# Middle attention rounds of TensorE, ScalarE and VectorE: three register loops replaced by written-out rounds

### What is the reference?

```python
x = x + 0.5 * ffn(layernorm(x))      # routed experts (8, top 2) and a shared MLP
x = x + attn(layernorm(x))
x = x + 0.5 * ffn(layernorm(x))

def attn(x, Wq, bq, Wk, bk, Wv, bv, Wo, bo):      # 16 heads of 128, d_model 256, t = 256
    q = (x @ Wq + bq).reshape(b, h, t, dh)        # heads are laid along the tokens here
    k = (x @ Wk + bk).reshape(b, t, h, dh).transpose(0, 2, 3, 1)
    v = (x @ Wv + bv).reshape(b, t, h, dh).transpose(0, 2, 1, 3)
    logits = einsum("bhtd,bhds->bhts", q, k) / sqrt(dh)
    weights = softmax(logits + causal_mask)
    out = einsum("bhts,bhsd->bhtd", weights, v)
    return out.transpose(0, 2, 1, 3).reshape(b, t, h * dh) @ Wo + bo
```

### Which lines change?

On each of the three engines, the loop with a register over rounds 1 to 6 becomes a Python loop, so that each of these rounds is written out with constants. The loops of GpSimd (over groups and pairs) and of SyncE stay.

```diff
         round(0, True, False)
         act.nop().then_inc(s_left, 1)
-        with act.Fori(1, NR - 1) as d:
+        for d in range(1, NR - 1):
             round(d, False, False)
         round(NR - 1, False, True)
...
         round(0, True, False)
         dve.nop().then_inc(s_left, 1)
-        with dve.Fori(1, NR - 1) as d:
+        for d in range(1, NR - 1):
             round(d, False, False)
         round(NR - 1, False, True)
...
         round(0, True, False)
         pe.nop().then_inc(s_left, 1)
-        with pe.Fori(1, NR - 1) as d:
+        for d in range(1, NR - 1):
             round(d, False, False)
         round(NR - 1, False, True)
```

### What does the profiler show before the change?

How to read it: one execution, slowest core, us unless ns; L and a number is a source line. 1 busy time by engine, 2 the same in 40 slices (tenths; PEclk the granted TensorE clock), 3 DMA queues, 4 the chain that set the end, 5 groups by cost and what they waited for, 6 DMA issues and landing times.

```text
span 1022.7 us, 22124 instructions
## 1 busy us (share of the span) xinstructions
PE 974.3 (95%) x6759; PEld 895.7 (88%) x6759; DVE 680.2 (67%) x1969; ACT 602.3 (59%) x1518; POOL 394.5 (39%) x447
## 2 busy tenths in 40 slices
PE   8998999798999999999999999999999999999996
PEld 8888998696999898898889889889888878899985
DVE  6855564687676776776676767767777766456465
ACT  4335773456766656657657657647658653477621
POOL 2874754764511232212333111413114275333274
PEclk9999999899999999999999999999999999999998
DMA  9625753232101111101111101101122021366434
GB/s 327 210 100 156 224 178 117 70 104 72 42 22 43 42 43 42 62 1 41 41 43 41 62 1 41 41 22 41 41 57 74 3 84 69 102 187 195 131 112 131
DMA packets 81711, 87.31 MB, mean 85 GB/s; under 512 B 15152, under 2 KB 67040, under 8 KB 81632
## 3 DMA queue, kind: packets, MB, share of 16 engines
q1 hardware_dynamic: 64928, 59.17, 18.4%
q0 software_dynamic: 6144, 16.79, 5.1%
q10 hardware_dynamic: 10560, 10.49, 2.9%
HBM read 43.43 MB, written 26.21 MB: 68 GB/s over the span
## 4 chain that ended last, share of the span: by engine, by line
PE 65%; DVE 10%; issue 9%; ACT 7%; POOL 4%; DMA 3%; SPq 1%; ACTq 0%; DVEq 0%; POOLq 0%
PE ps L125 19%; PE ps L127 17%; PE ps L126 17%; POOL expert_in L658 2%; DMA expert_in<-zeros 2%; ACT at_weights L1745 2%; PE ps L2153 2%; PE ps L1216 2%; DVE at_weights L1872 1%; PE ps L2084 1%; ACT at_headT_hi L1783 1%; PE ps L133 1%; POOL f_gathered L707 1%; PE ps L134 1%; DVE at_weightsT_lo L143 1%
## 5 line engine op out<-in xcount | busy, mean ns | idle before, releaser
L1601 POOL TENSOR_SCALAR at_weights<-at_weights,at_rsum 128x128 f32<-128x128 f32 (+1 forms) x128 | 96.3, 764 | 395.7 <-DVE at_rsum L1879 395.6
L1745 ACT ACTIVATE at_weights<-at_weights,at_neg_max 128x128 f32<-128x128 f32 (+1 forms) x256 | 113.8, 449 | 14.6 <-issue 7.0
L1883 DVE SCALAR_TENSOR_TENSOR at_headT_lo<-ps,at_bias,at_headT_hi 128x512 fp32r<-128x512 f32 x64 | 48.0, 751 | 81.5 <-ACT at_headT_hi L1783 81.5
L497 ACT ACTIVATE f_silu<-ps 128x512 f32<-128x512 f32 (+1 forms) x48 | 28.6, 597 | 119.4 <-PE ps L127 119.4
L707 POOL DMA_INDIRECT f_gathered<-expert_out,f_gather_ix_all x64 | 69.4, 1084 | 34.2 <-issue 19.1
L1740 ACT ACTIVATE at_weightsT_hi<-ps 128x384 fp32r<-128x384 f32 x128 | 55.8, 490 | 37.3 <-PE ps L2153 35.0
L125 PE MATMUL ps<-xT_hi,at_wq_hi 128*128 (+1 forms) x256 | 73.0, 285 | 3.8 <-DVE at_k L1883 3.8
L658 POOL DMA_INDIRECT expert_in<-f_xn,f_scatter_ix x64 | 65.2, 1019 | 28.3 <-issue 18.4
L125 PE MATMUL ps<-at_weightsT_hi,at_v_hi 128*128 128x256 f32 (+1 forms) x256 | 70.7, 276 | 5.2 <-DVE at_weightsT_lo L143 3.5
L125 PE MATMUL ps<-at_wo_hi,at_headT_hi 128*128 128x256 f32 x256 | 73.1, 286 | 1.5 <-DVE xT_lo L143 1.3
L127 PE MATMUL ps<-at_wo_hi,at_headT_lo 128*128 128x256 f32 x256 | 72.1, 282 | 0.0
(11 more groups left out here) (212 smaller groups left out, 3533.8 us busy)
## 6 DMA issues: line engine op xcount, KB each, us to landing
f_ex_rows<-expert_in SPq DMA_DIRECT2D x14, 640.0 KB, 4.4
expert_out<-f_ex_out ACTq DMA_DIRECT2D x14, 640.0 KB, 4.6
at_xT_pair_hi<-xT_hi SPq DMA_DIRECT2D x16, 512.0 KB, 3.1
at_xT_pair_lo<-xT_lo SPq DMA_DIRECT2D x16, 512.0 KB, 3.8
expert_in<-zeros SPq DMA_DIRECT2D x2, 2560.0 KB, 19.6
f_raw_wu<-in_L_ffn_w_up_gate SPq DMA_DIRECT2D x32, 128.0 KB, 3.3
x<-in_L_attn_x SPq DMA_DIRECT2D x4, 512.0 KB, 7.9
f_raw_wd<-in_L_ffn_w_down SPq DMA_DIRECT2D x16, 128.0 KB, 2.0
```

The source lines that it names most:

```text
L1601: nc.gpsimd.tensor_scalar(PR[:, u, 0, cols], PR[:, u, 0, cols], RS[:, u, 0, t:t + 1], None, ALU.mult).then_inc(s_norm[0], 1)
L1745: nc.scalar.activation(PR[:, u, b, cols], PR[:, u, b, cols], ACT.Exp, bias=NM[:, u, b, t:t + 1], scale=-1.0, accum_out=SUM[:, b, t:t + 1]) ...
L1883: nc.vector.scalar_tensor_tensor(out=lo, in0=bank(b), scalar=bias, in1=hi.bitcast(F32), op0=ALU.add, op1=ALU.subtract).then_inc(s_pr_lo, 1)
```

### How long did it take before?

| What | Before |
|---|---|
| time, median of 3 | 1020.87 us |
| profiled execution, its own time | 1024.38 us |
| its span | 1022.7 us |
| granted TensorE clock, mean | 0.99 |
| TensorE matmul busy | 974.3 us (95%) |
| TensorE weight load busy | 895.7 us (88%) |
| VectorE busy | 680.2 us (67%) |
| ScalarE busy | 602.3 us (59%) |
| GpSimd busy | 394.5 us (39%) |
| chain that ended last | PE 65%, DVE 10%, issue 9%, ACT 7%, POOL 4%, DMA 3% |
| instruction queues, packets and MB | 27 and 0.44; 52 and 0.43 |

### What did the forecast say?

TensorE was taken to bound the kernel where the change acts. Five jumps at 1.18 us gave 5.9 us, with nothing counted for registers: 1020.87 - 5.9 = 1015.0 us, between 1012.6 and 1017.6 us.

### Did it help?

The kernel after took 1009.0 us (median of 4 runs, 1005.35 to 1010.69), the one before 1021.06 us in the runs beside them (1020.71 to 1022.41).

A forecast was written before the change was run, and what follows sets the result against it.

The forecast's parts named there:

- What bounds the rounds: Middle rounds: TensorE, busy about 58 of every 60 us, bounds; only closing its gaps counts, with ScalarE late behind jumps.
- The jump: Rounds 2 to 6: ScalarE's lateness behind each jump back costs 1.18 us, times five 5.9 us saved.
- The registers: Register arithmetic in the looped rounds goes too, but was counted as saving nothing.
- More code: Five more copies of a round on three engines, each fetched once; rounds 0 and 7 show no such gap.
- The rival: Written-out code late to TensorE, two 1.5 us stalls in each of six rounds: 18 us, about 1033 us; slower 0.05.

### Why the saving was twice what was forecast

**The cause.** The kernel went from 1021.06 to 1009.0 us because ScalarE, and to a quarter VectorE, no longer keep TensorE waiting for the tiles that they split: the six middle rounds fell from 445.34 to 429.96 us. A round has eight slots, one per head and counted from 0; the first slot of rounds 2 to 6 stands behind a jump, slot 4 doesn't. Two things had made them late, in nearly equal parts. The first is ScalarE's loading of code around its jump back. With the jump announced to the engines, and still taken, and every register still computed, the rounds saved 8.05 us: 6.6 in the first slots and 1.6 in slots 4. The second is the address of a bias column worked out from a register, ahead of the keys and the head output on ScalarE and VectorE. It is the 7.33 us that the kernel with the announced jump still has over the written-out one (437.29 against 429.96). A kernel that keeps all loops but always adds one constant column, the wrong bias at the same work, saved 8.87 us; without the 1.6 us in slots 4, which its shorter code was rid of too, that is 7.2 us, nearly the same. Announced jump and constant column were not run together.

**What bounds the rounds: right.** A gap in TensorE was said to be all that counts, and ScalarE the engine that makes it. With ScalarE alone written out the kernel took 1011.5 us, with VectorE alone 1019.4, with TensorE alone 1023.24 beside 1023.11 before.

**The jump: right in kind, small in size.** The forecast priced a jump at 1.18 us, from the length of a round entered without one (73.24 us) against the others (74.42), 5.9 us for five. By first slots it is 1.29 to 1.34, so 6.5 to 6.7 us; the whole round hid a little of it, as round 1 differs in other slots too. Not counted at all was that code costs time in the middle of a pass as well, the 1.6 us in slots 4, in round 1 too, so that no comparison with round 1 shows it. That the price is the loading of code is shown by the announced jump, with which first slots fell from 10.79 to 9.47 us, to the length of the one without a jump, and by the transfers: from 403 to 735 us the second instruction queue moved 22 packets before and none with the jump announced. The stops themselves are in the trace: behind the branch into round 3 ScalarE's sequencer stood for 2.36 us and then for 1.36 us, with a packet of code that started at 455.6 us, within the first, and one at 458.0, as the second began.

**The registers: this is the step that failed.** The forecast counted nothing for register arithmetic, "TensorE's matmuls follow one another in the loop as they do outside it". That is true of TensorE and says nothing of the engines that feed it; the term put at nothing measured about 7.3 us. Both rounds that were compared, with and without a jump, carry the same register work, so the comparison could not show it. A loss was to be seen in the trace before: slot 4, without a jump, lasts 9.68 us in the loop and 8.97 in the written-out round 0. Of these 0.7 us some 0.28 are the idle time of 0.36 us ahead of the head output, which goes with the code: with the jump announced it is gone, though the register instruction still runs there for 0.05 us. The other 0.4 (9.40 against 8.98) go only with the register-addressed column. VectorE, which reads the same column, has its share: written out alone it took slot 4 from 9.68 to 9.44.

**Not every register costs.** With the constant column the waits still compared with registers, and slots 4 lasted 8.98 us as in the written-out kernel. With the jumps taken away and register counts kept, the slots 4 of those rounds whose column came out as a constant lasted 8.96 and 8.98 us, the others 9.38 to 9.57. So the price goes with the register-addressed column, at points where TensorE waits for the next tile. Whether it is working out the address or reading through it was not separated.

**More code: right.** With five more copies of a round, one instruction queue moved 0.79 MB in place of 0.44, while the other, without what the jumps had it load, fell from 0.43 to 0.33. TensorE's waits of the middle rounds shrank to 1.4 us. The rival, code that comes late to TensorE in each written-out round, did not show.

**What took some of it back.** At the end of attention the profiled execution was 15.26 us ahead, at its end 13.8: TensorE's clock was at 0.69 of full in one window of 5 us where it had been at 1.00 before. The runs spread over 1005.35 to 1010.69 us, with a mean granted clock of 0.993 in the fastest and 0.988 in the slowest. No experiment was made on that.

### What carries over to other kernels?

Price a loop by comparing like pieces of work inside and outside it (here the same slot, 9.68 against 8.97 us), on every engine that feeds the bounding one, and not only passes with and without a jump. Look for small idle times put down to "issue" in places where the bounding engine waits for the next tile, and don't take their cause from the instruction that they stand next to: here the idle time beside a register instruction went away with the code's loading and the register instruction stayed. Where the loop is to stay, announcing the branch was worth 0.6% here. The constant column was worth as much, but it gives a wrong result, as each head has its own bias: it prices a register-addressed operand and is no way out.

### What was not expected of the hardware?

- Of three engines that jump back at nearly the same time, only ScalarE's jump cost anything: with ScalarE alone written out first slots lasted 9.26 us, VectorE and TensorE still in loops. In that kernel the first instruction queue moved nothing from 403 to 735 us, and 18 packets with TensorE alone written out: it carries TensorE's code, and TensorE's jumps made it load none. Why VectorE's jump is hidden wasn't tried.
- ScalarE's six compare-and-branch instructions of the loop are records of 40 to 54 ns in the trace before. The 1.29 us per jump here are far above that, and announcing the branch took them away, so the branch itself is not the price.
- In the kernel with announced jumps one stop of ScalarE of 2 us came with a slot 4.2 us longer (15.96 against 11.71): TensorE waited 2.04 us, and its granted clock was then 0.50 from 784 to 788 us.
